# Other places for the side work of all four stages of a convolution and mixture-of-experts kernel

**Profiler page.** One profiled execution on the slowest core, in us unless ns is written; L12 is line 12 of the kernel. 1 busy time (PEld: TensorE's weight loads), 2 busy tenths in 40 slices (PEclk: granted clock), 3 DMA queues, 4 the chain that ended last, 5 costly groups with the idle time before them and its releaser, 6 DMA issues.

```text
span 305.6 us, 8481 instructions
## 1 busy us (share of the span) xinstructions
PE 277.5 (91%) x3312; PEld 179.0 (59%) x3312; DVE 231.4 (76%) x658; ACT 257.7 (84%) x495; POOL 120.8 (40%) x123
## 2 busy tenths in 40 slices
PE   8977998976999998999899999999979999988895
PEld 2552475644667663454677664445658787776562
DVE  6999769999978789938686789898748345388455
ACT  3889679898997999997988999998769898987463
POOL 6230151502653515050585313140955482559430
PEclk9999999999999999999999999999999999999999
DMA  6910000000000000000000000000000000000000
GB/s 151 301 46 0 3 3 3 3 0 2 0 3 2 3 3 0 2 2 1 2 11 12 0 2 2 1 2 2 1 19 2 1 2 2 11 0 3 11 1 17
DMA packets 7189, 4.84 MB, mean 16 GB/s; under 512 B 5089, under 2 KB 6830, under 8 KB 7086
## 3 DMA queue, kind: packets, MB, share of 16 engines
q1 hardware_dynamic: 7150, 4.31, 5.7%
HBM read 2.04 MB, written 0.52 MB: 8 GB/s over the span
## 4 chain that ended last, share of the span: by engine, by line
PE 41%; ACT 24%; DVE 17%; issue 8%; POOL 7%; DMA 1%; DVEq 0%; ACTq 0%; POOLq 0%
ACT wk L1287 6%; ACT wk L1282 4%; PE zl_ps L1536 4%; PE m_ps L1669 3%; PE ga_ps L1567 3%; ACT h_all L1318 3%; PE zh_ps L1533 3%; DVE prod L869 3%; PE ga_ps L1569 3%; PE ga_ps L1568 3%; PE m_ps L1652 2%; ACT dl L1268 2%; DVE samp L884 2%; PE m_ps L1681 2%; PE zh_ps L1545 2%
## 5 line engine op out<-in xcount | busy, mean ns | idle before, releaser
L869 DVE TENSOR_TENSOR prod<-ga_ps,wx 128x480 f32<-128x480 f32 x96 | 62.0, 652 | 33.5 <-PE ga_ps L1569 33.2
L1567 PE MATMUL ga_ps<-v_all,wk 128*128 128x80 f16 x576 | 78.8, 201 | 2.6 <-DVE prod L869 2.3
L554 POOL TENSOR_TENSOR prod<-prod 128x960 f32<-128x960 f32 (+1 forms) x20 | 36.4, 1819 | 112.3 <-DVE prod L869 112.3
L1569 PE MATMUL ga_ps<-v_all,wk 128*128 128x80 f16 x576 | 78.9, 201 | 0.0
L1568 PE MATMUL ga_ps<-v_all,wk 128*128 128x80 f16 x576 | 78.8, 201 | 0.0
L1282 ACT ACTIVATE wk<-zh_ps 128x512 f16<-128x512 f32 x108 | 65.4, 605 | 15.6 <-PE zh_ps L1533 14.3
L1567 PEld LDWEIGHTS ga_ps<-v_all,wk 128*128 128x128 f16 x576 | 56.6, 99 | 16.6 <-issue 9.0
L1287 ACT ACTIVATE wk<-zl_ps 128x512 f16<-128x512 f32 x108 | 65.0, 602 | 0.0
L1568 PEld LDWEIGHTS ga_ps<-v_all,wk 128*128 128x128 f16 x576 | 57.1, 99 | 8.1
L1569 PEld LDWEIGHTS ga_ps<-v_all,wk 128*128 128x128 f16 x576 | 57.2, 99 | 0.0
L1536 PE MATMUL zl_ps<-tab,sel_lo 128*128 128x512 f16 x108 | 41.6, 385 | 3.9 <-ACT wk L1287 0.2
(11 more groups left out here) (284 smaller groups left out, 613.9 us busy)
## 6 DMA issues: line engine op xcount, KB each, us to landing
v_all<-still SPq DMA_DIRECT2D x1, 1440.0 KB, 11.1
h_all<-in_W SPq DMA_DIRECT2D x1, 512.0 KB
w_s<-in_W SPq DMA_DIRECT2D x1, 512.0 KB
x_tok<-in_x SPq DMA_DIRECT2D x1, 384.0 KB, 6.2
out_dram<-x_tok SPq DMA_DIRECT2D x6, 64.0 KB, 1.8
w_high<-w_high SPq DMA_DIRECT2D x1, 256.0 KB, 3.3
const<-in_table SPq DMA_DIRECT2D x1, 218.0 KB, 2.7
vec<-in_vectors SPq DMA_DIRECT2D x1, 132.5 KB
```

What stands on the lines that cost most here:

```text
L554: then(pool.tensor_tensor(p[:, 0:3, :], p[:, 0:3, :], p[:, 3:6, :], ALU.add))
L869: dve.tensor_tensor(prod[q % 2][:].rearrange("p k n -> p (k n)")[:, f * PB * NV:(f + 1) * PB * NV] .rearrange("p (n c l) -> p n c l", n=PB ...
L1567: pe.matmul(to, w_h, high, start=True, stop=False)
L1569: ins = pe.matmul(to, w_l, step, start=False, stop=True)
```

**Old kernel.**

| | before |
|---|---|
| median of 3 executions | 307.43 us (307.43 to 307.44) |
| the profiled execution's own time | 307.44 us |
| its span | 305.6 us |
| TensorE matmul busy | 277.5 us (91%) |
| ScalarE busy | 257.7 us (84%) |
| VectorE busy | 231.4 us (76%) |
| GpSimd busy | 120.8 us (40%) |
| granted TensorE clock | 1.0 of full speed throughout |

**Computes.**

```python
def conv(x_ln, ...):                      # B,H,W,C = 8,16,16,64; G = 8 groups of 8 channels, K2 = 9 taps
    x_proj = x_ln @ w_in + b_in
    x1 = gelu(layer_norm(depthwise_conv3x3(x_ln, dw_kernel) + dw_bias) * ln_gamma + ln_beta)
    offset = (x1 @ w_off + b_off).reshape(B, H, W, G, K2, 2)
    mask = softmax((x1 @ w_mask + b_mask).reshape(B, H, W, G, K2))
    # every output pixel, group and tap: bilinear sample of the padded x_proj at pixel + tap + offset
    samp = bilinear_gather(pad(x_proj), px, py)
    return sum_over_taps(samp * mask) @ w_out + b_out

def moe(t, ...):                          # 2048 tokens, 8 experts, hidden 256, the two best experts
    weights, idx = normalised_top2(softmax(t @ Wr + br))
    y = gelu((layer_norm(t) * ln_g[e] + ln_b[e]) @ W1[e] + b1[e]) @ W2[e] + b2[e]      # for all e
    return sum_of_two(weights * y[idx])

x = x + conv(layer_norm(x), ...)
return x + moe(layer_norm(x), ...)
```

**Patch.** Only the numbers in the tables of places change; no instruction is added, taken out or altered in shape, and the buffers and semaphores are the same. Waits whose value is counted from a place (`units_done`, `tables_done`) follow the table. Many of the changed numbers belong to names that the stage does not use. The tables of the last stage and some of the others:

```diff
...
-ACT_SECOND = {"pad_image": 0.5, "project_high": 4.5, "image_out": 11.5, "conv_gelu": 14.5, "tap_exp": 16.5, "distances":
-              [20.5, 21.5, 22, 22, 26.5], "samples_out": 3.5, "zn_out": 10.5, "router_exp": 17.5, "hidden": [12.5, 12.5, 15,
-              15.5, 17.5, 17.5, 18.5, 18.5, 21.5, 22, 23, 23.5, 26, 26.5, 27.5, 28.5], "outputs_out": [19.5, 25.5, 29.5,
...
+ACT_SECOND = {"pad_image": 1.5, "project_high": 5.5, "image_out": 11.5, "conv_gelu": 14.5, "tap_exp": 16.5, "distances":
+              [19.5, 20, 20.5, 21.5, 21.5], "samples_out": 3.5, "zn_out": 10.5, "router_exp": 15.5, "hidden": [12.5, 12.5,
+              15, 15, 17.5, 18, 18.5, 18.5, 21.5, 22, 23, 23.5, 26, 26.5, 27.5, 28.5], "outputs_out": [19.5, 24.5, 30.5,
               33.5]}
...
-POOL_SECOND = {"tap_tree": [8.5, 16, 16.5, 16.5], "combine": [17, 29], "conv_rstd": 14, "inner_rstd": 7, "input_rstd": 15}
-POOL_THIRD = {"tap_tree": [5, 14, 20.5, 22.5], "combine": [23, 33.5], "conv_rstd": 7, "inner_rstd": 1.5, "input_rstd": 1.5}
-PE_LAST = {"input_t": 0, "convolve": [0, 0, 0, 0], "project": 0, "image_t": [16.5, 35], "conv_t": 42.5, "offsets": 19,
-           "table": [45.5, 47.5], "samples_t": 4.5, "project_out": 4.5, "experts_t": 11, "router": 15, "expert_in": [17.5,
-           19.5, 20, 22, 24.5, 27.5, 29, 29, 31.5, 34, 35.5, 37.5, 40.5, 41.5, 43.5, 45.5], "expert_out": [22.5, 26, 32, 32,
-           42.5, 44.5, 46.5, 48], "outputs_t": [34.5, 55.5], "b2": 0.5, "half_samples_t": 50, "half_project_out": 50.5,
-           "half_experts_t": 57.5, "half_router": 60.5, "zeros": [3.5, 6]}
...
-DVE_LAST = {"input_stats": 70.5, "input_norm": 42.5, "input_low": 0, "conv_stats": 29.5, "project_low": 0, "conv_norm": 26,
-            "image_out": 50.5, "positions": [32, 32.5, 35], "rows": [35.5, 44.5, 45.5, 55], "edges": 56.5, "hats": 40.5,
-            "tap_weights": [56.5, 71.5], "lane_sum": [0, 0, 2.5, 5, 7.5, 18.5, 0, 0.5], "residual": 0.5, "inner_norm": 4,
-            "zn_low": 10.5, "route": [16, 19, 33], "expert_weights": 36, "b2": 40, "bias_rows": 40.5, "router_parts": 18.5,
-            "w1_low": [10.5, 18, 24.5, 32.5], "outputs_in": [37, 54], "half_residual": 46, "half_inner_norm": 47.5,
-            "half_zn_low": 55.5, "half_route": [57.5, 58, 67], "half_expert_weights": 69.5, "lane_sums": [13.5, 26.5, 31,
-            45.5, 54.5, 64.5, 71]}
-POOL_LAST = {"tap_tree": [2, 10.5, 15, 33.5, 38, 47, 63, 63.5], "combine": [42.5, 68], "conv_rstd": 62, "inner_rstd": 1.5,
-             "input_rstd": 6, "half_inner_rstd": 44.5, "router_exp": 21, "half_router_exp": 57}
...
+POOL_SECOND = {"tap_tree": [13, 20, 21, 25], "combine": [28.5, 35.5], "conv_rstd": 16, "inner_rstd": 11, "input_rstd": 19.5}
+POOL_THIRD = {"tap_tree": [19, 22, 25.5, 26.5], "combine": [32.5, 32.5], "conv_rstd": 13.5, "inner_rstd": 9, "input_rstd": 0}
+PE_LAST = {"input_t": 7.5, "convolve": [4.5, 9, 15.5, 21], "project": 0, "image_t": [11.5, 25], "conv_t": 24.5, "offsets":
+           13.5, "table": [37, 27], "samples_t": 3.5, "project_out": 5.5, "experts_t": 11, "router": 15, "expert_in": [17.5,
+           19.5, 20, 22, 24.5, 27.5, 29, 29, 31.5, 35, 36, 36.5, 40.5, 40.5, 43.5, 46], "expert_out": [22.5, 26, 32, 32,
+           44.5, 44.5, 47, 48], "outputs_t": [34.5, 55.5], "b2": 25, "half_samples_t": 48.5, "half_project_out": 50.5,
+           "half_experts_t": 57, "half_router": 61.5, "zeros": [5.5, 11]}
...
+DVE_LAST = {"input_stats": 43, "input_norm": 41, "input_low": 5.5, "conv_stats": 17.5, "project_low": 6, "conv_norm": 16,
+            "image_out": 17.5, "positions": [20, 23, 23], "rows": [24.5, 27, 27.5, 34.5], "edges": 20, "hats": 25,
+            "tap_weights": [25.5, 29.5], "lane_sum": [3, 5.5, 10.5, 13, 16, 26.5, 0, 1], "residual": 3.5, "inner_norm": 5,
+            "zn_low": 9, "route": [13.5, 17.5, 28.5], "expert_weights": 35.5, "b2": 46.5, "bias_rows": 9.5, "router_parts":
+            24.5, "w1_low": [13.5, 15.5, 28.5, 34.5], "outputs_in": [37, 52], "half_residual": 47.5, "half_inner_norm": 47.5,
+            "half_zn_low": 56, "half_route": [57, 59, 67], "half_expert_weights": 68.5, "lane_sums": [15, 21.5, 29.5, 44, 46,
+            61, 69.5]}
+POOL_LAST = {"tap_tree": [1, 14, 26.5, 34, 37.5, 47.5, 54.5, 67.5], "combine": [28.5, 71], "conv_rstd": 31, "inner_rstd": 0,
+             "input_rstd": 3, "half_inner_rstd": 45, "router_exp": 15, "half_router_exp": 54}
...
```

More of the change, by code:

```diff
@@ L51 @@
 TINY = 2.0 ** -120
[L55 to L76, removed]
-ACT_SECOND = {"pad_image": 0.5, "project_high": 4.5, "image_out": 11.5, "conv_gelu": 14.5, "tap_exp": 16.5, "distances":
-              [20.5, 21.5, 22, 22, 26.5], "samples_out": 3.5, "zn_out": 10.5, "router_exp": 17.5, "hidden": [12.5, 12.5, 15,
-              15.5, 17.5, 17.5, 18.5, 18.5, 21.5, 22, 23, 23.5, 26, 26.5, 27.5, 28.5], "outputs_out": [19.5, 25.5, 29.5,
-              33.5]}
@@ L81 @@
[L81 to L93, removed]
@@ L101 @@
-ACT_LAST = {"pad_image": 0, "project_high": 61, "image_out": 10.5, "conv_gelu": 23, "tap_exp": 0, "distances": [18.5, 37.5,
-            38.5, 42.5, 57.5], "samples_out": 4, "zn_out": 11, "hidden": [18.5, 19.5, 20, 21.5, 26.5, 27, 29, 30.5, 31, 33,
-            36.5, 38.5, 41, 44, 45.5, 46], "outputs_out": [32, 48], "half_samples_out": 48.5, "half_zn_out": 57}
-DVE_LAST = {"input_stats": 70.5, "input_norm": 42.5, "input_low": 0, "conv_stats": 29.5, "project_low": 0, "conv_norm": 26,
-            "image_out": 50.5, "positions": [32, 32.5, 35], "rows": [35.5, 44.5, 45.5, 55], "edges": 56.5, "hats": 40.5,
-            "tap_weights": [56.5, 71.5], "lane_sum": [0, 0, 2.5, 5, 7.5, 18.5, 0, 0.5], "residual": 0.5, "inner_norm": 4,
-            "zn_low": 10.5, "route": [16, 19, 33], "expert_weights": 36, "b2": 40, "bias_rows": 40.5, "router_parts": 18.5,
-            "w1_low": [10.5, 18, 24.5, 32.5], "outputs_in": [37, 54], "half_residual": 46, "half_inner_norm": 47.5,
-            "half_zn_low": 55.5, "half_route": [57.5, 58, 67], "half_expert_weights": 69.5, "lane_sums": [13.5, 26.5, 31,
-            45.5, 54.5, 64.5, 71]}
@@ L111 @@
-POOL_LAST = {"tap_tree": [2, 10.5, 15, 33.5, 38, 47, 63, 63.5], "combine": [42.5, 68], "conv_rstd": 62, "inner_rstd": 1.5,
-             "input_rstd": 6, "half_inner_rstd": 44.5, "router_exp": 21, "half_router_exp": 57}
+PE_FIRST = {"input_t": 3.5, "convolve": [7, 8.5, 9, 9.5], "project": 6.5, "image_t": [10, 11.5], "conv_t": 14.5, "offsets":
+            15.5, "table": [23, 27], "samples_t": 12, "project_out": 8, "experts_t": 12.5, "router": 10, "expert_in": [10,
+            20, 26.5, 44.5, 47.5, 54, 56.5, 71, 74, 92.5, 101, 105.5, 108.5, 112, 113.5, 122], "expert_out": [11.5, 11.5,
+            13.5, 17, 19, 20.5, 23, 24], "outputs_t": [17, 25.5], "b2": 15, "bias_product": [0, 0, 0, 0, 4.5, 4.5, 4.5, 5.5],
+            "zeros": [19.5, 22.5, 19.5]}
@@ new lines @@
+ACT_FIRST = {"pad_image": 3.5, "project_high": 7.5, "image_out": 10.5, "conv_gelu": 14.5, "tap_exp": 18.5, "distances": [21,
+             21, 22, 22, 23], "samples_out": 6, "zn_out": 17, "router_exp": 8, "hidden": [6, 18, 24, 35, 35.5, 40, 47.5, 52,
+             60.5, 66.5, 69.5, 76, 76, 76.5, 77, 82.5], "outputs_out": [31.5, 31]}
+DVE_FIRST = {"input_stats": 13.5, "input_norm": 29, "input_low": 2.5, "conv_stats": 8.5, "project_low": 7, "conv_norm": 10.5,
+             "image_out": 10.5, "positions": [14.5, 17, 16.5], "rows": [17.5, 19.5, 20.5, 22], "edges": 15, "hats": 25,
+             "tap_weights": [22, 25], "lane_sum": [9.5, 9.5, 17.5, 17.5, 27, 28, 0, 3], "residual": 4.5, "inner_norm": 12,
+             "zn_low": 2, "route": [4, 13, 14.5], "expert_weights": 14.5, "b2": 14, "bias_rows": 5, "router_parts": 0,
+             "w1_low": [6.5, 10.5, 13, 25.5], "outputs_in": [17.5, 9.5], "second_stats_": 0, "second_norm": 0}
@@ new lines @@
+POOL_FIRST = {"tap_tree": [8, 10, 16.5, 29.5], "combine": [0.5, 21], "conv_rstd": 9, "inner_rstd": 4.5, "input_rstd": 19.5}
+PE_SECOND = {"input_t": 1, "convolve": [5, 5.5, 6, 7], "project": 4.5, "image_t": [11.5, 13.5], "conv_t": 14, "offsets": 15,
+             "table": [34.5, 35.5], "samples_t": 3, "project_out": 4.5, "experts_t": 10, "router": 12, "expert_in": [11.5,
+             13, 13.5, 13.5, 16, 17, 18.5, 18.5, 19, 19, 22.5, 23, 24, 25, 27, 28], "expert_out": [17.5, 22, 26, 31.5],
+             "outputs_t": [34.5, 35.5], "b2": 9.5}
@@ new lines @@
+PE_THIRD = {"input_t": 1, "convolve": [5.5, 6.5, 7.5, 8.5], "project": 4.5, "image_t": [9.5, 12.5], "conv_t": 14, "offsets":
+            15.5, "table": [33.5, 35.5], "samples_t": 3, "project_out": 4.5, "experts_t": 8, "router": 11.5, "expert_in":
+            [12, 13, 13.5, 14, 16.5, 16.5, 18.5, 19, 20.5, 21, 22.5, 23, 24.5, 25, 27, 28], "expert_out": [18, 22, 26.5,
+            31.5], "outputs_t": [33.5, 34], "b2": 21}
+ACT_SECOND = {"pad_image": 1.5, "project_high": 5.5, "image_out": 11.5, "conv_gelu": 14.5, "tap_exp": 16.5, "distances":
```

(22 more changed lines are left out.)

**After the run.** Change in run time: +1.0%.

The kernel after takes 310.62 us (median of 4 executions, 310.62 to 310.63) against 307.43 us before: ratio 1.0104, 95% interval 1.0087 to 1.0121. It is 3.2 us slower. The prediction was 305.8 us and named faster as the likeliest side.

A forecast was written before the change was run, and what follows sets the result against it. The prediction took work as fixed and the little idle time between instructions as the bound on gains. From 307.4 us it took 1.5 (last stage) and 0.5 (other stages), added 0.4 (feature tables): 305.8 us, range 303.8 to 308.2.

The forecast's parts named there:

- The step that failed: Stages other than the last: 0.5 us gained from later places for waiting work, less 0.4 us for first-stage feature tables.
- the little idle time that there was to win: All engines: work unchanged, only idle time can change; a better order wins hardly more than one or two us per stage.
- The term of 0.4 us for asking for the feature table at 23 in place of 24.5: First stage: TensorE asks for feature tables at 23, closer behind VectorE's products at 22; 0.4 us lost.
- The term of 1.5 us for 3 of 6.2 us of VectorE's waits at the two residuals: Last stage: some 3 of 6.2 us of VectorE's waits for project_out go; 1.5 us counted on the path.
- The rival that GpSimd's combine and router power, placed ahead of the tap trees, make VectorE wait at lane sums: VectorE waits about 1 us at each of two or three lane sums, banks fill; about 309 us; slower side 0.27.
- The premise that the middle stages keep nearly the same order: Middle stages: GpSimd's second-stage list is identical, and exponentials stay beside each other between the same gelus.

**Why the prediction was wrong.**

**Main cause.** The change makes the kernel 3.2 us slower (307.43 to 310.62 us) because it bunches side work in the first two stages. In the first stage VectorE makes the interpolation factors (the hats, 0.90 us), directly behind them their product with the softmax mask (the column weights, 3.56 us), and a little later two lane sums in one piece of 1.67 us. VectorE stays away from the two gather banks in PSUM for 4.3 us at a stretch, TensorE fills both and stands, and ScalarE waits 0.88, 0.62 and 0.46 us for selection matmuls. With only these two entries (column weights, lane sums) put back the kernel took 308.86 us, 1.76 us less. In the second stage ScalarE's five distance passes (how far a sampling position lies from each neighbouring column) moved forward, the last by five units, into a stretch in which ScalarE has next to no idle time (busy 19.64 of 20.00 us from 112 to 132 us of the kernel before), and an expert matmul group of 1.9 us moved ahead of the small matmul that ScalarE waits for. In a kernel with the changed second stage alone (308.89 us) putting the distances back gave 307.90 us, and the matmul group as well 307.52 us, level with the 307.51 us of the kernel before.

**The step that failed: the three stages before the last were counted as 0.5 us gained from later places and 0.4 us lost at the early feature table, so 0.1 us gained in all.** They lost 3.0 us when two of them were run one at a time: the first stage alone took 309.19 us and the second 308.89 us, against 307.54. The prediction reasoned from the little idle time that there was to win and from the nearly equal order of the middle stages. Small idle time bounds only what can be gained. It had no term for side work that now comes in one piece while the next engine waits, and the tables show that work: in the first stage hats and column weights both at place 25, low W1 at 25.5, and lane sums at 27 and 28.

**The term of 0.4 us for asking for the feature table at 23 in place of 24.5.** It was not needed for the loss. In the profiled execution with the table alone put back the first stage was 0.43 us shorter (58.62 for 59.05 us), but its executions spread over 1.7 us. With the table left early and VectorE's two entries put back, the first stage was 57.23 us long, exactly as before the change. So the early table cost at most some 0.4 us, and only while VectorE's work was bunched.

**The term of 1.5 us for 3 of 6.2 us of VectorE's waits at the two residuals.** The waits fell by more, from 6.2 to 1.1 us in all, but the stage from the last chunk's first weights to the end went only from 86.98 to 86.84 us. The term was therefore 1.4 us too large as the net of this stage. Either VectorE's slack had covered these waits, or the new waits of 4.5 us at the lane sums ate the gain; no run here tells these apart.

**The rival that GpSimd's combine and router power, placed ahead of the tap trees, make VectorE wait at lane sums, with the kernel at 309 us.** Its side came true by another cause, which is luck. The waits came (GpSimd stood 12.0 us at the combine, VectorE 3.5 and 0.9 us at two lane sums), more than the rival had counted, and yet the last stage was no longer than before.

**The premise that the middle stages keep nearly the same order.** GpSimd's list in the second stage did keep its order. But the entries that cost 1.4 us there are on ScalarE and TensorE: a distance pass of some 0.5 us moved forward by five units, and one matmul group by half a step.

**What to carry to other kernels.**

In a software pipeline with two buffers between engines, judge a new order by the longest stretch in which an engine does not come back to the shared buffer, not by its busy sum: here some 10 us of VectorE work in a window of 12.6 us went with 11.6 us of TensorE work when it was spread and 10.1 us when it was bunched. Put filler where the engine waits anyway, and put a small matmul that another engine stands for ahead of a long group. When many places move at once, run the stages one at a time first: the losses of the first and second stage added up to within 0.2 us of the whole, and two entries of each of the two explained them.

**What the runs showed of the hardware.**

VectorE and GpSimd lengthen each other's instructions, and in these traces it is the one that starts second that is lengthened. The column weights (two SBUF inputs, 128x1440) took 1.65 us in most places. In the kernel after they started at 74.23 us, while an addition of GpSimd's tap tree ran, and took 3.56 us. In the kernel before they started at 77.76 us, when the addition then running had 0.2 us left, took 1.74 us, and the addition that GpSimd began at 78.07 us took 2.15 us in place of the usual 0.86. The hats (128x1440, one input and a scalar) took 0.90 us, and 2.05 us where they started during an addition. GpSimd's tree in the kernel after, beside the hats of 73.30 us and the column weights:

```profile
73.46 2.81 POOL L555 TENSOR_TENSOR prod<-prod 128x960 f32<-128x960 f32 x1 [12.41 <-DVE prod L870]
76.35 2.16 POOL L556 TENSOR_TENSOR prod<-prod 128x320 f32<-128x320 f32 x1
78.59 0.92 POOL L557 TENSOR_TENSOR prod<-prod 128x320 f32<-128x320 f32 x1
```

The `weigh` at 77.71 us, with one input in PSUM, kept its 0.65 us beside that tree. The Trainium skill, page "GPSIMD Engine Reference", section "Key points", says that GpSimd shares its SBUF interfaces with VectorE, with contention for VectorE instructions in a two-port mode or with two SBUF inputs; by that rule the column weights are exposed and the `weigh` is not, and their durations agree. The hats have one SBUF input and are exposed by it only if they run in a two-port mode, which no row states; their 2.05 us fits that they do.

So moving a piece of VectorE work also changes its length, by as much as 1.9 us here. A lengthened piece did not by itself make ScalarE wait. The hats of the kernel before were lengthened by 1.15 us with no such wait behind them. In the run with column weights and lane sums put back, two pieces of low W1 took 2.26 us in place of 0.86 (at 75.23 us), and the first stage lost nothing. Conversely, a bunch of three pieces of normal length made ScalarE wait 1.30 us. How the 1.9 us within the 4.3 us stretch of the kernel after divides the loss was not run apart.

The part of a kernel that a change leaves alone can repeat closely from trace to trace: the kernel with only the second stage changed starts every ScalarE instruction of the first stage within 0.04 us of the kernel before. In the trace with only the first stage changed the first stage began 0.35 us later (29.30 for 28.95 us), so lengths of stages are safer to compare than times from the start.
